# Causal attention with quantised feed-forward: probability-value products of two key tiles issued together every second step

## What was changed

`times_v` is no longer called in every step for the step before, but in each even step for the two steps before, one right after the other, at the same place in the step. `prob` gets four buffers instead of three, and the exponential of a step waits for the product of four steps ago. The room comes from `resid`: the residual sum is written over the rows of the input, and the first layer norm reads and writes them in place; the second half of the feed-forward's output tile uses the first buffer of `prob`. Everything else in the order of the engines stays.

```diff
+PROBS = 4
+assert STEPS % PROBS == 0
...
-        prob = sb("prob", [P, 3, NKV, CHUNK])
+        prob = sb("prob", [P, PROBS, NKV, CHUNK])
...
-        resid = sb("resid", [P, TILES, DM])
...
-        z = [s_sb, resid]
+        z = [s_sb, prob[:, 0].rearrange("p j (t d) -> p (j t) d", d=DM)]
...
-                    last = pe.matmul(ps_o[VW * j:VW * (j + 1), q0:CHUNK], vst[par][:, kt, j], prob[:, n % 3, j, q0:CHUNK],
+                    last = pe.matmul(ps_o[VW * j:VW * (j + 1), q0:CHUNK], vst[par][:, kt, j], prob[:, n % PROBS, j, q0:CHUNK],
...
                         if slot == PV_SLOT:
-                            if n:
+                            if n and n % 2 == 0:
+                                times_v(b, par, n - 2)
                                 times_v(b, par, n - 1)
-                            elif not first:
+                            elif n == 0 and not first:
+                                times_v(b - 1, 1 - par, STEPS - 2)
                                 times_v(b - 1, 1 - par, STEPS - 1)
...
             every_batch(pe, batch)
+            times_v(NB - 1, 1, STEPS - 2)
             times_v(NB - 1, 1, STEPS - 1)
...
-                if head == 0 and not (isinstance(b, int) and b == 0 and n < 3):
-                    act.wait_ge(pv_done, b * STEPS + n - 2)
+                if head == 0 and (b or n >= PROBS):
+                    act.wait_ge(pv_done, b * STEPS + n - PROBS + 1)
...
-                act.activation(rows[:, b, t], resid[:, t], ACT.Identity, scale=rstd[:, t:t + 1],
+                act.activation(rows[:, b, t], rows[:, b, t], ACT.Identity, scale=rstd[:, t:t + 1],
...
-                    if i == 0 and not (isinstance(b, int) and b == 0):
-                        dve.wait_ge(y_done, b * 8)
-
-                    dve.scalar_tensor_tensor(out=resid[:, 2 * i:2 * i + 2], in0=rows[:, b, 2 * i:2 * i + 2], scalar=2.0,
+                    dve.scalar_tensor_tensor(out=rows[:, b, 2 * i:2 * i + 2], in0=rows[:, b, 2 * i:2 * i + 2], scalar=2.0,
...
-                        last = dve.bn_stats(stats[:, t], resid[:, t])
+                        last = dve.bn_stats(stats[:, t], rows[:, b, t])
```

More of the change, by code:

```diff
@@ L738, in exp @@
                 i = n * NKV + head
-                if head == 0 and not (isinstance(b, int) and b == 0 and n < 3):
-                    act.wait_ge(pv_done, b * STEPS + n - 2)
+                if head == 0 and (b or n >= PROBS):
+                    act.wait_ge(pv_done, b * STEPS + n - PROBS + 1)
                 act.wait_ge(scores, b * STEPS * NKV + i + 1)
-                act.activation(prob[:, n % 3, head, q0:CHUNK], ps_t[:, i % RING, q0:CHUNK], ACT.Exp,
+                act.activation(prob[:, n % PROBS, head, q0:CHUNK], ps_t[:, i % RING, q0:CHUNK], ACT.Exp,
                                scale=DH ** -0.5).then_inc(exped, 1)
@@ L1134, in mask @@
                 wait_apart(pool, exped, (b * STEPS + n + 1) * NKV)
-                block_ = prob[:, n % 3, :, q0:q0 + P]
+                block_ = prob[:, n % PROBS, :, q0:q0 + P]
                 pool.affine_select(out=block_, in_=block_, compare_op=ALU.is_ge, fill=0.0, base=0,
```

## What the kernel has to compute

```python
xn = x * jax.lax.rsqrt(jnp.mean(x * x, axis=-1, keepdims=True) + EPS) * norm_w
...
scores = jnp.einsum('brknd,bkmd->brknm', q5, k) / scale
scores = jnp.where(causal, scores, jnp.float32(-jnp.inf))
p = jax.nn.softmax(scores, axis=-1)
s = jnp.einsum('brknm,bkmd->brknd', p, v)
s = s.reshape(b, N_HEADS, n, D_HEAD).transpose(0, 2, 1, 3).reshape(b, n, d)
return x + s @ w_o
...
x = _layernorm(x + _L0_attn_ref(...))
x = _layernorm(x + _L0_ffn_ref(x, ...))
```

## Where the time went without the edit

| | |
|---|---|
| time, median of 3 | 1263.21 us |
| profiled execution, its own time | 1261.72 us |
| span in the profile | 1259.7 us |
| granted TensorE clock, mean | 0.952 |
| TensorE busy | 1137.5 us, 90% |
| VectorE busy | 1010.8 us, 80% |
| ScalarE busy | 916.8 us, 73% |
| GpSimd busy | 417.9 us, 33% |
| TensorE's share of the chain that ended last | 72% |
| probability-value products (line 576) | 328.0 us, 3072 matmuls, 8 for a step |
| score products (line 558) | 479.2 us, 1536 |
| maximum products (line 544) | 452.7 us, 1536 |

### Profiler output for the unedited kernel

How to read it: one execution, slowest core, us unless ns; L and a number is a source line. 1 busy time by engine, 2 the same in 40 slices (tenths; PEclk the granted TensorE clock), 3 DMA queues, 4 the chain that set the end, 5 groups by cost and what they waited for, 6 DMA issues and landing times.

```text
span 1259.7 us, 23530 instructions
## 1 busy us (share of the span) xinstructions
PE 1137.5 (90%) x7460; PEld 498.6 (40%) x7460; DVE 1010.8 (80%) x3189; ACT 916.8 (73%) x2138; POOL 417.9 (33%) x628
## 2 busy tenths in 40 slices
PE   5499989999999999999999999999999999985552
PEld 2123433543344434543454335433444344334341
DVE  5688778888888888888888888888888888813995
ACT  3147767787777878787868777887778776775785
POOL 2013422235222522352133422352325212122774
PEclk9569999999999999999999999999999999997686
DMA  3732461206030423024300612060304230000222
GB/s 105 162 52 69 148 127 22 32 2 114 28 52 1 90 52 52 2 54 88 52 2 6 135 23 32 2 113 28 52 1 84 58 52 2 1 2 0 68 100 101
DMA packets 45690, 68.23 MB, mean 54 GB/s; under 512 B 10112, under 2 KB 27264, under 8 KB 45568
## 3 DMA queue, kind: packets, MB, share of 16 engines
q1 hardware_dynamic: 45568, 66.74, 25.3%
HBM read 41.81 MB, written 24.12 MB: 52 GB/s over the span
## 4 chain that ended last, share of the span: by engine, by line
PE 72%; DVE 7%; issue 6%; DMA 5%; ACT 4%; POOL 3%; SPq 2%; POOLq 0%; ACTq 0%; DVEq 0%
PE ps_o L576 21%; PE ps_t L558 18%; PE ps_m L544 18%; PE ps_j L527 4%; PE ps_j L499 3%; PE ps_j L514 2%; ACT prob L742 2%; PE ps_j L494 2%; DMA scratch<-parts 2%; DVE masked L922 1%; DMA qst<-max_rows 1%; ACT resid L820 1%; DVE resid L1031 1%; DVE stats L1040 1%; DMA out_dram<-resid 1%
## 5 line engine op out<-in xcount | busy, mean ns | idle before, releaser
L742 ACT ACTIVATE prob<-ps_t 128x512 f32<-128x512 f32 (+3 forms) x1536 | 686.2, 496 | 242.6 <-PE ps_t L558 239.2
L922 DVE CUSTOM_DVE_ANT_0 masked<-ps_m,causal 128x128 bf16<-128x128 f32 (+3 forms) x1024 | 446.6, 486 | 75.2 <-PE ps_m L544 68.4
L558 PE MATMUL ps_t<-qst,kst 99*128 99x512 bf16 (+3 forms) x1536 | 479.2, 330 | 6.6 <-DMA qst<-max_rows 4.8
L544 PE MATMUL ps_m<-kst,qst 96*128 96x512 bf16 (+3 forms) x1536 | 452.7, 336 | 22.3 <-DMA qst<-scratch 17.6
L926 DVE TENSOR_REDUCE maxes<-ps_m 128x1 f32<-128x512 f32 x512 | 331.3, 685 | 52.3 <-PE ps_m L544 47.4
L1136 POOL TENSOR_SCALAR_AFFINE_SELECT prob<-prob 128x512 f32<-128x512 f32 x256 | 162.6, 635 | 579.8 <-ACT prob L742 579.8
L576 PE MATMUL ps_o<-prob,vst 128*32 128x512 f32 (+3 forms) x3072 | 328.0, 499 | 4.0 <-ACT o_sb L751 2.7
L544 PEld LDWEIGHTS ps_m<-kst,qst 96*128 96x128 bf16 x1536 | 140.1, 98 | 283.7 <-DVE maxes L922 93.1
L558 PEld LDWEIGHTS ps_t<-qst,kst 99*128 99x128 bf16 x1536 | 147.7, 98 | 181.6 <-ACT prob L742 107.7
L576 PEld LDWEIGHTS ps_o<-prob,vst 128*32 128x32 f32 x3072 | 61.6, 108 | 130.8 <-issue 83.6
L922 DVE DVE_READ_ACCUMULATOR2_ANT maxes<- 128x1 f32 x1024 | 84.7, 83 | 0.0
(11 more groups left out here) (124 smaller groups left out, 887.6 us busy)
## 6 DMA issues: line engine op xcount, KB each, us to landing
qst<-scratch SPq DMA_DIRECT2D x192, 128.0 KB, 5.5
scratch<-parts SPq DMA_DIRECT2D x15, 768.0 KB, 5.7
rows<-in_L_attn_x_dram SPq DMA_DIRECT2D x8, 1024.0 KB, 8.4
kst<-scratch SPq DMA_DIRECT2D x48, 128.0 KB, 4.2
out_dram<-s_sb SPq DMA_DIRECT2D x4, 1024.0 KB, 4.5
out_dram<-resid SPq DMA_DIRECT2D x4, 1024.0 KB, 4.4
scratch<-parts SPq DMA_DIRECT2D x10, 384.0 KB, 3.8
qst<-max_rows SPq DMA_DIRECT2D x96, 8.0 KB, 1.8
```

The lines of the kernel that those rows point to most:

```text
L544: last = pe.matmul(ps_m[:, g, n * length:(n + 1) * length], qst[u // 2][0:KROWS, NKV * (u % 2) + j, qt * P:(qt + 1) * P], kst[par][0:KROWS ...
L558: pe.matmul(ps_t[:, i % RING, q0:CHUNK], kst[par][:, head, kt * P:(kt + 1) * P], qst[u // 2][:, NKV * (u % 2) + head, c * CHUNK + q0:(c + ...
L742: act.activation(prob[:, n % 3, head, q0:CHUNK], ps_t[:, i % RING, q0:CHUNK], ACT.Exp, scale=DH ** -0.5).then_inc(exped, 1)
L922: last = dve.tensor_tensor_reduce(masked[:, i % 2, m * length:(m + 1) * length], view[:, m, :], causal[:, CHUNK - length:CHUNK], 1.0, NEG, ...
```

## Forecast, written ahead of the run

The prediction took TensorE to bound the attention stretch. Pairing was to relieve it of 192 x 0.32 = 61 us, about half of it kept (32 us), from 1263 to likeliest 1231 us, range 1203 to 1259.

## Measured

Change in run time: +2.6%.

The changed kernel takes 1297.47 us (median of 4 runs, 1296.36 to 1299.12) against 1262.68 us of the kernel before beside it: ratio 1.026, 95% interval 1.0207 to 1.0314. It is slower by some 35 us; 1231 us was forecast, with a range of 1203 to 1259.

What follows compares the result with a forecast made beforehand.

Steps and rivals of the forecast that it cites:

- TensorE sets the time in the attention part: Attention stretch, 200 to 1100 us: bound by TensorE, busy 889 of 900 us, VectorE 771, ScalarE 699.
- a value product costs 0.32 us at its borders: TensorE in attention: each entry to and exit from a probability-value product together cost about 0.32 us, 384 times, some 120 us.
- a pair saves this once: TensorE in attention: the second product of a pair follows without the gap, relieving TensorE of 192 x 0.32 = 61 us.
- The 0.15 us behind the product: TensorE after a value product: next product starts 1.00 us later, where columns explain 0.85, so 0.15 us too many.
- The 0.17 us ahead of it: TensorE before a value product: 0.39 us from the previous product's start at 568.76 to 569.15, 0.17 us too many.
- half of the relief would be kept, 32 us: Attention stretch: of the 61 us relief on TensorE, about half, 32 us, is expected as gain.
- three full maximum banks would feed VectorE for the 1.9 us of a pair: VectorE during a pair: up to 1.9 us of TensorE is about what three full banks last at 0.68 us each.
- the wait in the run between two pairs: TensorE after a pair: narrow products come faster than VectorE and ScalarE read them, so TensorE waits; no separate size given.
- The counter-case: Attention pairs: VectorE starved 0.3 us more per pair, TensorE blocked afterwards; 0.4 us lost per pair, 1278 us; slower 0.09.
- the in-place residual costs or brings nothing: Residual kept in the input rows: takes away one wait that had long been fulfilled, worth nothing.

## Afterwards

### Why the prediction missed: the readers of the score and maximum banks took back more than the borders gave

**Main cause.** The changed kernel took 1297.5 us, 35 us more than before, because issuing two value products (probabilities times values) in every second step makes TensorE's output uneven, and the three PSUM banks for scores and the three for maxima, from which ScalarE and VectorE read its results, don't level it. TensorE's time at the borders of the value products (what passes beyond the columns when it goes from other products to these and back) fell by 50 us over the attention part, while its waits for free score banks rose by 52 us and for free maximum banks by 42 us. Only the pairs do it: with each product issued in its own step again, and the four probability buffers and the in-place residual kept, the kernel took 1263.6 us. And it is the readers' pace: with half-width exponentials and half-width maxima reductions, and TensorE's work and order unchanged, the paired kernel took 1209.4 us and the one without pairs 1240.7 us, so the same pairs gained 31 us.

**That TensorE sets the time in the attention part** was right: from 200 to 1100 us of the kernel before it was busy 889 of 900 us. What the prediction didn't draw from the same row is how near the next two were: VectorE 771 us, 86%. An average of 86% leaves 14% for unevenness, and the pair moves up to 1 us of TensorE's work out of one step into the next, where a step lasts 2.75 us on average (1055.8 / 384).

**That a value product costs 0.32 us at its borders, and that a pair saves this once** was right in kind and a fifth too high in size. The 0.15 us behind the product was typical (median 0.145 us). The 0.17 us ahead of it was not: the median is 0.10 us, and the product that was read off, at 569.15, had also waited for its output bank, which ScalarE had copied out until 569.01, as this row of the kernel before shows:

```profile
568.42 0.59 ACT L751 ACTIVATE o_sb<-ps_o 128x512 f32<-128x512 f32 x1
```

Over all products the borders cost 0.26 us with such waits and 0.24 us without. Between the two products of a pair 0.03 us is left. The saving was 50 us, not 61; about 5 of the 50 are waits of this kind that went away.

**That half of the relief would be kept, 32 us,** is the step that failed. It put the loss by waiting at 29 us; TensorE's waits for banks rose by 94 us. The prediction took it that three full maximum banks would feed VectorE for the 1.9 us of a pair. In the trace they mostly weren't full: at the start of the 144 pairs of batches 2 to 7, three banks held maxima that VectorE had yet to read, or to finish reading, in 24 cases, two in 66, one in 36, and none in 18. In the pair that starts at 584.97 us in the trace of the changed kernel it went like this: ahead of it TensorE started scores 0.49 us apart, each after an exponential had freed its bank, and the maximum products behind them in the same order came no faster. At its start VectorE was on its last bank and then idled 1.69 us. The prediction named the wait in the run between two pairs, but gave it no size of its own. That run is held to the readers' pace: the last two score products of the steps without a value product wait 48 us more than before, so that little is stored up for the next pair.

**The counter-case** (VectorE starved in the burst and TensorE blocked afterwards) was the right mechanism, given as 1278 us; slower had a chance of 9%. VectorE's waits for maximum products rose from 82 to 132 us in 900 us, 0.3 us per pair, as it had said. TensorE's loss was sized with 0.4 us lost per pair; the waits for banks rose by 94 us, 0.49 us per pair. The counter-case also left ScalarE out, whose part is as large: the waits ahead of scores rose by 52 us. Added up from all distances between TensorE's starts, less the time of the columns, the attention part is 39 us worse (-50 at borders, +94 ahead of scores and maxima, -5 ahead of the other products); from its first to its last value product it is 35 us longer.

**That a short pair is harmless** was believed after the result, too, and was wrong. With pairs only for the key tiles of 256 and 128 query columns, which together last no longer than one product of 512, the kernel took 1263.3 us instead of the 1245 to 1255 expected. 14.5 us of borders were saved, and 13.5 us more were waited for score banks, around the end of the step that had lost its value product. The value product had been the time in which ScalarE caught up.

**That the in-place residual costs or brings nothing** was right: with it and the fourth buffer, but without pairs, the ratio to the kernel before was 0.998 (0.9955 to 1.0007).

The Trainium skill, "TensorEngine Tiling (Array Packing)", section Performance Considerations, warns that after a fourfold speed-up of TensorE by tiling the copying out of PSUM may become the bottleneck. Here TensorE was relieved of far less, 50 us of 1055.8, and yet the readers of PSUM took it back, while neither was over 86% busy before. Not their average rate was short but their pace in each step.

What stays open: how much of the loss another spread of the maximum products over even and odd steps would bring back, and how many banks would level the pairs. Neither was tried: that three banks are too few is shown only by making their readers faster, not by more banks.

### What to carry to other kernels

Before moving work in an in-order engine that feeds others through a few banks, write down for each single step what that engine and each reader need, not the average over the stretch. A piece of work whose result nobody reads at once, such as an accumulating product, is the readers' time to catch up; bunching it saves its borders only if the readers have that time to spare in the steps left without it. When two readers hang on one order, relieving one moves the wait to the other: here 25 and 30 us for each alone, 87 us for both.

### What the runs showed of the hardware that was not expected

Two groups of eight float32 matmuls in four column groups of 32 follow each other with 0.03 us beyond their columns (median of 192 cases), where a change from full-width products costs 0.10 us (median of 382 cases) and the change back 0.145 us (383). This goes with the mode, not with the type: a full-width float32 product starts within 0.01 us of the end of a bfloat16 product's columns (median of 180 cases). The 16 matmuls of 512 columns took 1.92 us on the timeline, a single group 1.06 or 1.07 us.
